# A vision tower on one core: the first loads cut differently, and GpSimd's block building moved ahead of two other jobs

### Which function is being tuned?

```python
out = concatenate([cls, einsum('bnf,df->bnd', patches, W) + b], axis=1) + pos_enc   # patches: 16 x 36 x 768
...
xn = _layernorm(out)
x_inner = xn @ w_up.T                       # 256 -> 1024
x_m, z = split(x_inner, 2, axis=-1)
...
q, k, v = _headwise(xc, w_q), _headwise(xc, w_k), _headwise(x_m, w_v)   # 128 blocks of 4 x 4 each
ifg_in = concatenate([q, k, v], axis=-1)
```

### Which lines change?

The first two chunks of patches and token weights come in transfers of their own (four pieces of 1, 1, 2 and 2 chunks in place of three of 2). The blocks are loaded right behind them and have a semaphore of their own. GpSimd builds `bd_t` and `bd` before the low part of the up weights and the zeroing, not behind them. The zeroing writes the same bytes as float32 words.

```diff
-        v = take(G * 512).bitcast(F16).rearrange("p (w g m) -> p w g m", w=2, g=G)
+        v_words = take(G * 512)
+        v = v_words.bitcast(F16).rearrange("p (w g m) -> p w g m", w=2, g=G)
...
-        ld_patch = [sem(f"ld_patch{i}") for i in range(3)]
+        FIRST_LOADS = (slice(0, 1), slice(1, 2), slice(2, 4), slice(4, 6))
+        ld_patch = [sem(f"ld_patch{i}") for i in range(len(FIRST_LOADS))]
...
-            for i in range(3):
-                k = slice(2 * i, 2 * i + 2)
+            for i, k in enumerate(FIRST_LOADS):
                 sp.dma_start(tokw[:, k, :], tok_w[:, k, :]).then_inc(ld_patch[i], 16)
                 sp.dma_start(patch_sb[:, k, :], patches[:, k, :]).then_inc(ld_patch[i], 16)
+            for dst, src in ((blk[:, :, :], blocks), (blk_t[:, :, :], blocks_t)):
+                sp.dma_start(dst, src).then_inc(ld_blocks, 16)
             sp.dma_start(posw[:, :, :], pos).then_inc(ld_first, 16)
             sp.dma_start(colp[:, :], cols).then_inc(ld_first, 16)
             sp.dma_start(wup[:, :, :], w_up).then_inc(ld_up, 16)
-            for dst, src in ((blk[:, :, :], blocks), (blk_t[:, :, :], blocks_t), (wg[:, :, :], w_gates),
+            for dst, src in ((wg[:, :, :], w_gates),
                              (wdn[:, :, :], w_down)):
                 sp.dma_start(dst, src).then_inc(ld_attn, 16)
...
-            pool.wait_ge(up_hi_done, 1)
-            pool.tensor_tensor(up_hl[:, 1, :, :], wup[:, :, :], up_hl[:, 0, :, :], ALU.subtract).then_inc(up_lo_done, 1)
-
-            pool.wait_ge(tok_mm, 4)
-            pool.wait_ge(up_lo_done, 1)
-            pool.memset(v[64:128, :, :, :], 0.0).then_inc(v_zeroed, 1)
-            pool.wait_ge(v_zeroed, 1)
-
-            pool.wait_ge(ld_attn, 64)
+            pool.wait_ge(ld_blocks, 32)
             for dst, src in ((bd_t, blk_t), (bd, blk)):
                 pool.tensor_tensor(dst.rearrange("p n (a b) -> p n a b", b=4),
                                    src[:, :, :].unsqueeze(2).broadcast_to([128, 12, 32, 4]),
                                    in_block[:, :].unsqueeze(1).unsqueeze(3).broadcast_to([128, 12, 32, 4]),
                                    ALU.mult).then_inc(bd_done, 1)
 
+            pool.wait_ge(up_hi_done, 1)
+            pool.tensor_tensor(up_hl[:, 1, :, :], wup[:, :, :], up_hl[:, 0, :, :], ALU.subtract).then_inc(up_lo_done, 1)
+
+            pool.wait_ge(tok_mm, 4)
+            pool.wait_ge(up_lo_done, 1)
+            pool.memset(v_words[64:128, :], 0.0).then_inc(v_zeroed, 1)
+            pool.wait_ge(v_zeroed, 1)
...
-            for i in range(3):
+            for i, part in enumerate(FIRST_LOADS):
                 pe.wait_ge(ld_patch[i], 32)
                 for hf in range(2):
                     for m in range(DC):
-                        for k in (2 * i, 2 * i + 1):
+                        for k in range(part.start, part.stop):
...
-            pe.wait_ge(ld_attn, 64)
+            pe.wait_ge(ld_attn, 32)
```

More of the change, by code:

```diff
@@ L231, in vit_tower @@
         up_hi_done, up_lo_done, xuhi_done, xulo_done = sem("up_hi_done"), sem("up_lo_done"), sem("xuhi_done"), sem("xulo_done")
-        ld_attn = sem("ld_attn")
+        ld_attn, ld_blocks = sem("ld_attn"), sem("ld_blocks")
         ld_ffn = sem("ld_ffn")
@@ L560, in _ @@
                                            start=k == 0, stop=k == TOK_K - 1)
-                        if i == 2:
+                        if part.stop == TOK_K:
                             mm.then_inc(tok_mm, 1)
```

### What does the profiler show before the change?

One profiled execution on the slowest core, in us unless ns is written; L12 is line 12 of the kernel. 1 busy time (PEld: TensorE's weight loads), 2 busy tenths in 40 slices (PEclk: granted clock), 3 DMA queues, 4 the chain that ended last, 5 costly groups with the idle time before them and its releaser, 6 DMA issues.

```text
span 582.8 us, 11482 instructions
## 1 busy us (share of the span) xinstructions
PE 514.2 (88%) x4298; PEld 397.2 (68%) x4298; DVE 415.5 (71%) x880; ACT 306.8 (53%) x604; POOL 105.7 (18%) x91
## 2 busy tenths in 40 slices
PE   6698778489899999999999999999998894999726
PEld 4576447367577777777777777777775584977425
DVE  0658577846778777787777777777777779536787
ACT  1426764745455655555654545445454376563652
POOL 6927029230000000000000000000022586210000
PEclk9889968678999999999999999999999895568857
DMA  8702000010254353543534535345310000000001
GB/s 324 290 1 100 1 2 1 2 39 16 74 193 137 150 179 112 188 149 138 186 127 166 157 130 191 127 159 171 118 40 1 2 1 1 3 1 2 1 1 42
DMA packets 12608, 54.25 MB, mean 93 GB/s; under 512 B 2016, under 2 KB 2656, under 8 KB 12064
## 3 DMA queue, kind: packets, MB, share of 16 engines
q1 hardware_dynamic: 12576, 53.84, 26.6%
HBM read 53.08 MB, written 0.76 MB: 92 GB/s over the span
## 4 chain that ended last, share of the span: by engine, by line
PE 76%; DVE 13%; ACT 6%; issue 3%; DMA 1%; POOL 0%; SPq 0%; DVEq 0%; ACTq 0%
PE bank L719 33%; PE bank L738 17%; PE bank L577 2%; PE bank L558 2%; PE bank L934 2%; PE bank L809 2%; PE bank L826 2%; PE bank L697 2%; DVE arena L1729 2%; ACT arena L1096 2%; PE bank L537 1%; PE bank L863 1%; PE bank L912 1%; PE bank L624 1%; PE bank L852 1%
## 5 line engine op out<-in xcount | busy, mean ns | idle before, releaser
L719 PE MATMUL bank<-arena 128*128 128x296 f16 x1560 | 217.2, 289 | 0.0
L719 PEld LDWEIGHTS bank<-arena 128*128 128x128 f16 x1560 | 152.7, 98 | 43.7
L738 PE MATMUL bank<-arena 128*128 128x296 f16 x780 | 119.4, 289 | 3.3 <-DVE arena L1501 3.3
L1549 DVE TENSOR_TENSOR arena<-arena 128x296 f32<-128x296 f32 x128 | 61.5, 481 | 60.1 <-ACT arena L1119 57.5
L1119 ACT ACTIVATE arena<-bank 128x296 f32<-128x296 f32 x130 | 53.6, 413 | 86.5 <-PE bank L719 86.5
L738 PEld LDWEIGHTS bank<-arena 128*128 128x128 f16 x780 | 75.8, 98 | 26.4 <-DVE arena L1501 4.8
L1100 ACT ACTIVATE arena<-stage 128x768 f16<-128x768 f32 x64 | 53.7, 842 | 46.0 <-PE bank L738 46.0
L1497 DVE TENSOR_TENSOR arena<-arena,bank 128x296 f32<-128x296 f32 x130 | 59.9, 462 | 4.4
L494 POOL TENSOR_TENSOR wup<-l1w,wraw 128x1024 f16<-128x1024 f32 x3 | 6.4, 2128 | 308.2 <-ACT wraw L1153 308.2
L1501 DVE TENSOR_TENSOR arena<-arena 128x296 f16<-128x296 f32 x130 | 61.3, 472 | 0.3 <-ACT arena L1126 0.3
L1530 DVE TENSOR_TENSOR arena<-stage,arena 128x768 f16<-128x768 f32 x62 | 58.9, 951 | 0.0
(11 more groups left out here) (279 smaller groups left out, 785.6 us busy)
## 6 DMA issues: line engine op xcount, KB each, us to landing
stage<-w_experts SPq DMA_DIRECT2D x32, 768.0 KB, 5.5
arena<-mask_rows SPq DMA_DIRECT2D x31, 592.0 KB, 4.1
arena<-patches SPq DMA_DIRECT2D x3, 576.0 KB, 5.9
l1w<-l_w SPq DMA_DIRECT2D x1, 1536.0 KB, 15.6
wup<-w_up SPq DMA_DIRECT2D x1, 1024.0 KB, 8.3
wraw<-ffn_w SPq DMA_DIRECT2D x1, 1024.0 KB, 12.9
wup<-ffn_w SPq DMA_DIRECT2D x1, 1024.0 KB, 4.8
arena<-tok_w SPq DMA_DIRECT2D x3, 256.0 KB, 4.1
```

The lines of the kernel that those rows point to most:

```text
L719: mm = pe.matmul(dst[:, 0:HT], w[:, slot, w_at], half(x, k, hf), start=n == 0, stop=n == 5)
L738: mm = pe.matmul(bank[2 * hf + m][:, 0:HT], w[:, slot, w_at], x[:, hf, :], start=False, stop=last and i == 2, skip_group_check=True)
L1549: d.tensor_tensor(gated[:, hf, :], sg[:, hf, :], mask_ring[:, j, hf * HT:(hf + 1) * HT], ALU.mult).then_inc(gated_done, 1)
```

### How fast was the old version?

| what | value |
| --- | --- |
| time, median of 3 runs | 587.58 us (586.68 to 595.11) |
| profiled execution: its own time | 584.52 us |
| profiled execution: span | 582.8 us |
| TensorE busy | 514.2 us, 88% |
| VectorE busy | 415.5 us, 71% |
| ScalarE busy | 306.8 us, 53% |
| GpSimd busy | 105.7 us, 18% |
| patch matmul L558, one, min / median / max | 406 / 406 / 847 ns |
| VectorE L1301, one pass over 128x592 at 19.99 | 0.77 us |
| GpSimd L451, zeroing 64x8192 float16 at 19.19 | 6.92 us |
| blocks: issued at 5.22, median to landing | 7.5 us |
| granted TensorE clock, 0 to 19.0 us / 19.0 to 29.6 us | 1.00 / 0.82 |

### What did the forecast say?

The path over the first 45 us was taken through first loads, patch matmuls, first normalization and up projection. 2.4 + 0.7 us gained, about 1.0 given back: some 2 us less of 587.6, so 585.4 us, range 582.0 to 588.8.

### Faster or slower?

The kernel now needs 1.7% more time.

| what | before | changed |
| --- | --- | --- |
| median of 22 runs each | 592.55 us | 599.02 us |
| ratio, with 95% interval | | 1.0173 [1.0117, 1.0228] |
| profiled execution: its own time / span | 584.52 / 582.8 us | 592.27 / 590.6 us |
| TensorE busy | 514.2 us | 517.9 us |
| VectorE busy | 415.5 us | 420.9 us |

The account below looks back on a forecast made before the run.

Parts of the forecast that it names:

- the small passes, if held, slip to about 17.5: VectorE's position-row passes, beside GpSimd's blocks, end about 17.5 us; the first addition, at 16.02 before, comes about 1.5 us later.
- about 1.0 us given back: Position rows held by GpSimd's blocks: the smaller transfers' gain is lost and about 0.5 us more.
- The strongest way to the other side: Small VectorE passes alternate with three GpSimd passes, end near 22; addition 6 us late, kernel about 589.5 us; no own chance.
- 2 us of slack in the normalization: First normalization: slack of 2 us, set with the 2.4 us won back against an addition 6 us late.
- The gain of 2.4 us: Low half of the normalized tokens: with blocks built before, the first VectorE pass is some 2.4 us shorter, on the path.
- The gain of 0.7 us by smaller first transfers: First loads: TensorE starts 0.8 to 1.1 us earlier; the third piece may hold it a few tenths, so 0.7 us.

### Why was the prediction wrong?

The main cause: GpSimd's passes for the blocks, the up weights' low part and the zeroing now lie exactly where VectorE prepares the position and class-token rows, and hold four of its six small passes. These four took 0.18 or 0.24 us each before and 2.46, 2.64, 4.11 and 3.53 us after, so the first normalization started on TensorE at 26.64 in place of 18.73 us. This delay of 7.91 us accounts for the whole 7.8 us by which the profiled execution grew. With one wait added that lets those passes go first, and nothing else changed, the kernel took 0.9887 [0.9835, 0.9939] of the time before, where the change alone took 1.0173 [1.0117, 1.0228]. With GpSimd's old order put back and the new loads kept it took 0.9916 [0.9864, 0.9969], so the loads are not the cause.

The forecast was 585.4 us with a range of 582.0 to 588.8, slightly faster; the runs had a median of 599.02. The forecast counted from 587.58 us, a median of 3 runs, and 22 runs of the same kernel gave 592.55: 5 of the 13.6 us lie in that base and say nothing of the change.

- The forecast that the small passes, if held, slip to about 17.5 and the first addition comes about 1.5 us late: this is the step that failed. The hold itself was foreseen, its length was not. The estimate let all passes through behind the blocks. In the trace each GpSimd pass holds one of them, at most one more gets through before the next, and there were four GpSimd passes. The zeroing, which the forecast judged only by when its result is needed, was the fourth. The last of the small passes ended at 26.46, not 17.5, and the additions ended with it at 26.47; the first had ended at 16.48 before. So the term of about 1.0 us given back (1.2 by its own parts, the 0.7 gained and 0.5 more) measured 7.9 us at the start of the normalization. The start was off as well, without deciding anything: both loads landed later than assumed, so the blocks began at 13.27, not 11.6, and the position rows at 13.62, not 11.67. Moving the columns' load ahead left three holds, and a zeroing twice as long lengthened the last hold by as much (3.53 to 6.95 us).
- The strongest way to the other side had the small passes alternate with three GpSimd passes and end near 22, with a time of 589.5 (589.2 by its own terms). It had the mechanism and one hold too few; it also relied on 2 us of slack in the normalization, and none showed: TensorE's start there came 7.91 us later and the up projection's 7.84. It deserved the main place: that two VectorE passes of the kernel before took 3.2 and 3.3 us beside the block passes, and not 0.8, was the same evidence for both.
- The gain of 2.4 us because the blocks no longer hold the low half of the tokens: the hold went, from 6.47 us for the two passes to 1.62. The path did not gain 2.4 us. In the changed kernel TensorE had stood idle for 7.7 us, and the eight matmuls of the mean then took 4.00 us in place of 2.16; the granted clock was 0.50 there (26.6 to 29.1), the lower of the two levels, and 1.00 in the same place before. From the mean's start to the up projection it was 10.90 us after and 10.97 before. With one wait added, so that the small passes go first, the projection started 1.55 us earlier than before and then ran 1.25 us longer.
- The gain of 0.7 us by smaller first transfers: TensorE did start earlier, at 4.42 in place of 5.22, but its patch matmuls ended at 18.95 in place of 18.89. The count of matmuls in each stretch, of the patch matmuls' line alone, before and then changed, shows where it went (stretch, its length, TensorE busy and count, weight loads, granted clock, DMA share, GB/s):

```profile
6.00:7.00 1.00, 1.00 (x4) 0.71 (x3) 1.00 0.95 366
...
9.00:10.00 1.00, 1.00 (x6) 0.76 (x5) 1.00 1.11 398
...
12.00:14.00 2.00, 2.00 (x10) 1.58 (x9) 1.00 1.06 409
```

```profile
6.00:7.00 1.00, 1.00 (x4) 0.69 (x3) 1.00 0.93 280
...
9.00:10.00 1.00, 1.00 (x4) 0.77 (x3) 1.00 1.10 383
...
12.00:14.00 2.00, 2.00 (x10) 1.58 (x9) 1.00 0.94 372
```

  The six patch matmuls that run between 7 and 9 us start over 2.4 us (6.3 to 8.7 before, 6.5 to 8.9 after), the six between 11 and 12 us over 1.2 (10.7 to 11.9 and 10.8 to 12.0): a factor of two, as between the engine's levels of 1.2 and 2.4 GHz. One matmul is recorded with 687 ns in the slow part (the very first with 847 or 849) and 406 in the quick one. Before, the quick ones began at about 9 us, after the change at about 9.8. The earlier start only added slow matmuls. Why the rise came later was not tried, and these loads alone do not set it: in the kernel with the zeroing as float16, with the same first loads, the quick ones began at 7.8 us and the patch matmuls ended at 18.34. The granted clock in these rows stands at 1.00 throughout and does not show it; the matmuls' own rows do.

The Trainium skill, "SBUF — State Buffer", section "SBUF: two separate sides", says that VectorE and GpSimd share one pair of ports under an exclusive lock, held for a whole instruction, and that a VectorE pass with two inputs in SBUF is concerned only when the GpSimd pass reads SBUF. These runs agree on both points: the hold lasted to the end of the GpSimd pass each time, the zeroing held a copy for 3.53 us but, with the added wait, left a pass with two inputs at 0.46 us, and in the kernel before the block passes stretched two such passes from 0.77 to 3.21 and 3.34 us.

### What carries over to other kernels?

Before a GpSimd pass is moved, list VectorE's passes in the new place, small ones too. Each that feeds the path can cost a whole GpSimd pass if it is of a kind that was held here (a copy, a pass with a column operand, a pass with both inputs in SBUF beside a GpSimd pass that reads); price these by the GpSimd passes that follow, not by their own length. Where several small passes feed the path, let GpSimd wait for the last of them; here that wait turned 1.0173 into 0.9887, and GpSimd's blocks started at 13.54 in place of 13.27 us. A microsecond saved ahead of a burst of matmuls may come back as slower matmuls (0.80 us at the start of the patch matmuls had become a loss of 0.06 at their end), so look for the gain at the end of the burst and not at its start.

### What did the runs show of the hardware that was not expected?

- A zeroing reads nothing and still holds a VectorE copy of 16 elements, for its full length: 3.53 us beside 3.51, 6.95 beside 6.92. A two-input pass beside the zeroing was not held (0.46 us), nor a pass with one input in a bank beside it (0.77 us at 25.38, with the added wait), nor was an addition that reads a bank beside the block passes (0.46 us).
- In the changed kernel the hold is one-sided: GpSimd's block passes took 2.77 and 2.78 us, and 2.77 each with the added wait, where they held nothing. In the kernel before, GpSimd paid too: its second block pass began at 28.92, while a VectorE pass with two inputs was still running, and took 3.30 us.
- Zeroing the same bytes as 4096 float32 words in place of 8192 float16 elements takes 3.51 us for 6.92.
- Issuing eight patch loads and two block loads ahead of the columns moved the columns' issue from 4.16 to 7.30 us; one block load alone took 1.38 us to issue (0.47 before). In the three other kernels with this order of loads the slower of the two took 1.07 to 1.41 us.
